# Moving the loads of Wq from SyncE's DMA queue to ScalarE's

**Trace summary.** The page is one execution under the profiler, slowest core; times in us unless marked ns, Lnnn a source line. Parts: engine busy times, 40 slices in busy tenths (PEclk is TensorE's granted clock), DMA queues, the critical chain, the costliest instruction groups (busy, mean ns, idle before and its releaser), DMA issues.

```text
span 129.7 us, 2816 instructions; the slowest of 8 cores (127.0 to 129.7 us)
## 1 busy us (share of the span) xinstructions
PE 117.2 (90%) x1016; PEld 97.8 (75%) x1016; DVE 65.0 (50%) x118; ACT 48.7 (38%) x127; POOL 34.6 (27%) x40
## 2 busy tenths in 40 slices
PE   0089999999999999999999929999999999999991
PEld 0067888577999997989998617987886627999990
DVE  0358680101876987584998897542011088104211
ACT  4132220106346565556178511558567234100000
POOL 5000120000016300050055994599000000692000
PEclk9999999999999999999999995599999999999998
DMA  2999999999898800029100000000000049002231
GB/s 60 229 279 298 315 325 311 318 336 353 287 325 273 274 31 5 0 51 371 83 5 0 0 0 0 0 8 0 5 3 5 0 114 372 27 0 106 96 141 61
DMA packets 4557, 17.73 MB, mean 137 GB/s; under 512 B 862, under 2 KB 1374, under 8 KB 3776
## 3 DMA queue, kind: packets, MB, share of 16 engines
q1 hardware_dynamic: 4544, 17.56, 41.7%
HBM read 16.25 MB, written 1.31 MB: 135 GB/s over the span
## 4 chain that ended last, share of the span: by engine, by line
PE 88%; DVE 4%; DMA 4%; issue 1%; ACT 1%; SPq 0%; DVEq 0%; ACTq 0%
PE PS L737 16%; PE PS L785 14%; PE PS L986 14%; PE PS L926 7%; PE PS L882 6%; PE PS L939 5%; PE PS L949 5%; DMA wq_f<-in_wq 4%; PE PS L895 3%; PE PS L818 3%; PE PS L750 3%; PE PS L859 2%; DVE mpart L567 2%; PE PS L886 1%; PE PS L715 1%; DVE as_ L613 1%
## 5 line engine op out<-in xcount | busy, mean ns | idle before, releaser
L785 PEld LDWEIGHTS PS<-fold,xT 128*128 128x128 f32 x160 | 18.4, 192 | 1.5 <-issue 1.5
L785 PE MATMUL PS<-fold,xT 128*128 128x56 f32 (+1 forms) x160 | 19.1, 276 | 0.0
L567 DVE TENSOR_REDUCE mpart<-PS 98x8 f32<-98x2048 f32 x8 | 18.2, 2273 | 0.3 <-PE PS L818 0.3
L442 ACT ACTIVATE e<-PS 128x784 f32<-128x784 f32 x16 | 12.8, 824 | 11.5 <-PE PS L926 11.5
L737 PE MATMUL PS<-x_hi,wq_hi 128*128 128x512 f32 x25 | 7.8, 449 | 7.0 <-ACT wq_hi L371 7.0
L432 ACT ACTIVATE ex<-PS,neg 128x124 f32<-128x124 f32 x32 | 11.2, 364 | 5.2 <-DVE neg L574 5.1
L340 POOL TENSOR_TENSOR ex<-ex,rinv 128x992 f32<-128x992 f32 x4 | 7.4, 1842 | 21.4 <-DVE rinv L580 21.4
L986 PE MATMUL PS<-wo_hi,oT_hi 128*128 128x320 f32 x40 | 12.5, 312 | 0.0
L986 PE MATMUL PS<-wo_hi,oT_lo 128*128 128x320 f32 x40 | 12.4, 309 | 0.0
L986 PE MATMUL PS<-wo_lo,oT_hi 128*128 128x320 f32 x40 | 12.4, 309 | 0.0
L366 POOL TENSOR_TENSOR xres<-xres,bias 128x640 f32<-128x640 f32 x4 | 6.2, 1575 | 20.4 <-DMA bias<-in_bias 20.4
(11 more groups left out here) (122 smaller groups left out, 211.9 us busy)
## 6 DMA issues: line engine op xcount, KB each, us to landing
xT<-in_xt SPq DMA_DIRECT2D x3, 1280.0 KB, 19.5
wq_f<-in_wq SPq DMA_DIRECT2D x5, 320.0 KB, 7.9
wqT<-in_wqT SPq DMA_DIRECT2D x1, 1600.0 KB, 14.6
wo_f<-in_wout SPq DMA_DIRECT2D x1, 1600.0 KB, 7.3
xT<-in_xt SPq DMA_DIRECT2D x5, 256.0 KB, 7.1
xres<-in_xres SPq DMA_DIRECT2D x1, 1280.0 KB, 6.5
wkca<-in_wkca SPq DMA_DIRECT2D x1, 960.0 KB, 10.4
wk<-in_wk SPq DMA_DIRECT2D x1, 960.0 KB, 17.0
```

The costliest lines, as they stand in the source:

```text
L442: nc.scalar.activation(e[p % E_BUFS].rearrange("p (s n) -> p s n", s=SETS), ps, ACT.Exp, scale=SCALE).then_inc(e_made, 1)
L567: nc.vector.tensor_reduce(mpart[:, :, d], PS[0:NQ, 0:R, :].rearrange("p r (o n) -> p (r o) n", o=2), AX.X, ALU.max)\
L785: last = mul(PS[:, 6 + g % 2, c0:c0 + len(hs) * GW], xT[:, n, j, at:at + P], fold[:, PIECE_AT[j, hs[0]]:PIECE_AT[j, hs[-1]] + 1, :].rearra ...
```

**Starting point.**

| what | value |
|---|---|
| time, median of 3 runs | 130.46 us (130.4 to 130.72) |
| the profiled execution: its time, its span | 131.22 us, 129.7 us |
| spans of the 8 cores | 127.0 to 129.7 us |
| busy share of the span: TensorE matmuls, VectorE, ScalarE, GpSimd | 90%, 50%, 38%, 27% |
| share of TensorE in the chain that ended last; of the DMA of Wq | 88%; 4% |
| SyncE's queue q1 | 17.56 MB, packets busy 41.7% of 16 engines' span |

**Computes.**

```python
query = hidden_states @ Wq                       # [2, 2048, 640] @ [640, 640]
keyt, valt = enc @ Wk, enc @ Wv                  # 124 keys per batch
hs = _mha(query, keyt, valt)
ca_q1 = jnp.einsum('btc,th->bch', ca, Wq_ca)[:, indices, :]
ca_hs1 = _mha(ca_q1, residual, residual)         # keys and values are x itself
ca_q2 = ca_hs1 @ Wq
ca_hs2 = _mha(ca_q2, ca @ Wk_ca, ca @ Wv_ca)
out = (hs + ca_hs2) @ Wout + b_out + residual
```

**Modification.** The five `dma_start` of Wq's slices leave SyncE's loop and become the first instructions of ScalarE, ahead of its wait for `one` and its table load. The semaphores, and the waits on them, stay as they are.

```diff
@@ block.sync @@
             for k in range(KT):
                 sp.dma_start(xT[:, 0, k, :], xt_in[0, :, k, :]).then_inc(xq_in[k], 16)
-                sp.dma_start(wq_f[:, k, :], wq_in[k]).then_inc(wq_s[k], 16)
                 if k == 3:
                     for to, of in ((ident[:, :], ident_in), (masks[:, :], masks_in), (caq[:, :], caq_in), (wcaT[:, :, :], wcaT_in)):
@@ block.scalar @@
             def copy(to, of):
                 return nc.scalar.activation(to, of, ACT.Copy)
 
+            for k in range(KT):
+                act.dma_start(wq_f[:, k, :], wq_in[k]).then_inc(wq_s[k], 16)
             act.wait_ge(one_made, 1)
```

**After the run.** Change in run time: +1.3%.

The kernel became slower: 132.28 us (median of 4 runs, 131.47 to 133.19) against 130.56 us before on the same chip (4 runs, 130.4 to 130.72), a ratio of 1.0133 with a 95% interval of 1.008 to 1.0186. In this document medians are over all executions of a kernel, while ratios leave out those in a second, slower state of the chip. The profiled execution took 132.38 us with a span of 130.8 us, where the one before took 131.22 and 129.7 us.

What follows compares the result with a forecast made beforehand. The prediction took the landing of Wq's first slice, which releases TensorE, to bound the kernel. It counted 0.25 us of gain from earlier issue and nothing for the other moves, giving 130.2 us, range 129.3 to 131.1 us.

Steps and rivals of the forecast that it cites:

- only the landing of Wq's first slice, its slice 0, lies on the path that sets the end: At the start: of all loads the change moves, only this one counts, since TensorE stands still until 7.01 us for it.
- a gain or loss there passes on nearly whole: From TensorE's start to the end: a shift in the landing reaches the time nearly whole, TensorE being the chain for most.
- the second slice of Wq: After the start: wq_hi starts at 8.84 us, its matmuls at 13.27 us, over 3 us of slack after the conversion.
- both first slices would land together: Start loads: x's and Wq's first slices, 576 KB side by side, land together near 5.7 to 6.1 us.
- x would give up its lead: x's first slice loses its lead (4.53 us) at no cost: x_hi takes 0.43 us beside ScalarE's 0.74 us.
- The step that failed: Landing of Wq's first slice beside x's: near 5.7 to 6.1 us, counted as 0.25 us of gain.
- the prediction's rate of 237 GB/s: DMA engines in the first 7 us: 1,078 KB moved while busy for 4.55 us, taken as already the limit.
- The gain from issuing earlier: Wq's first slice issued near 1.06 instead of 1.50 us: some of that 0.44 us gained, counted as 0.25 us.
- ScalarE's table load still ends before the data is there: ScalarE at the start: its table load comes later but ends before Wq's first slice lands, so it counts nothing.
- The rival: x's second slice shares the engines with Wq's first: 256 KB more, 1.1 us, 131.5 us; chance 0.21 for slower by over 0.3%.

Runs made afterwards that it cites:

- run 140: Not a label, 140 counts packets; the run meant: only Wq's first slice moved to ScalarE's queue, against the kernel before; 132.25 us, ratio 1.0113.

**Why the prediction was wrong.**

The prediction was 130.2 us with a range of 129.3 to 131.1 us; 132.28 us was measured, slower by 1.33% (0.8% to 1.86%).

**The main cause.** The first slice of Wq, for which TensorE waits at the start, lands later when it runs through a second queue beside x's first slice than behind it in the same queue: on the slowest core at 7.43 us instead of 6.05 us, and TensorE starts at 8.40 us instead of 7.01 us. Three runs show that the second queue does it, and neither ScalarE as the issuer nor the number of loads that it issues. With that one slice alone on ScalarE's queue, the others left where they were, the kernel took 132.25 us, 1.13% more than before (0.71% to 1.56%). On the slowest core of that run 140 of the slice's 144 packets had begun by 6.0 us and the last only behind 7 us, while SyncE's queue was already handing over slices that nothing waited for (0.45 MB by 6.0 us, of which x's first slice is 0.26 MB). With the first two pairs of slices on ScalarE's queue in their old order, and nothing beside them until the first slice of Wq was there, it took 130.46 us, a ratio of 0.9979 (0.9958 to 1.0). And with the first slice left behind x's and the other four on ScalarE's queue, these had moved 0.99 MB when the first one landed, at 10.64 us on the slowest core, and the kernel took 134.51 us.

**What held.** The prediction said that only the landing of Wq's first slice, its slice 0, lies on the path that sets the end, and that a gain or loss there passes on nearly whole. So it was: the start moved by 1.39 us on the slowest core, the span by 1.1 us (129.7 to 130.8), and the second slice of Wq, converted at 10.60 us and used at 14.48 us, still had 3.9 us of slack. It also said that both first slices would land together, and that x would give up its lead; x's was used at 7.11 us and Wq's at 7.52 us, together but late.

**The step that failed** is the landing time of Wq's first slice beside x's: "side by side, the two first slices are 576 KB as before, and they should land together near 5.7 to 6.1 us". The term that the prediction counted as a gain of 0.25 us was a loss: the slice landed at 7.43 us on the slowest core, 1.38 us later than before. A slice has landed when the last of its packets has, and not when the engines have moved as many bytes as it holds. On the slowest core 595 KB had moved by 5.0 us (119 GB/s x 5 us), as much as both slices together, and the slice was complete 2.4 us later; by 7.0 us the two queues had moved 0.46 and 0.48 MB, some 0.20 and 0.15 MB of it for later slices. The profile before already had the warning: at the prediction's rate of 237 GB/s, which is a mean over 16 engines, 576 KB from the first bytes at 7 - 4.55 = 2.45 us on would be complete at 4.9 us, and the slice landed at 6.05 us. The rate fell too, from 154 to 135 GB/s over the first 7 us on that core. Over all eight cores it did not fall: they moved 137.5 GB/s each in the mean of the first 5 us before, and 138.6 after.

The Trainium skill states, in "DMA: Bandwidth & Descriptors" under "Issuing engines are not separate DMA queues", that DMAs issued by several engines run on the same 16 DMA engines and interleave, and that issuing from several at once saves only the sequencer's time. The trace agrees as to the interleaving (7.11 and 7.52 us for the two first uses); of the saved issuing time nothing reached TensorE.

**The gain from issuing earlier.** The prediction counted 0.25 us for an issue at 1.06 us instead of 1.50 us. The slice was issued at 1.06 us, but TensorE's earliest start on any core was 6.05 us against 5.83 us before, and the mean of the eight 6.96 us against 6.37 us. The claim that ScalarE's table load still ends before the data is there missed on three cores. On core 3 the Exp behind the load ran from 5.08 to 5.28 us, and wq_hi followed at 5.19 us, with no idle time between. These are not the cores that set the time.

**The rival.** The way to a slower kernel that the prediction named, x's second slice taking its share while Wq's first is under way, at 131.5 us and a chance of 0.21 for slower, was the better account. With SyncE held back until Wq's first slice had landed, so that nothing stood behind the two queues' first slices, seven of eight cores started at 6.90 us or earlier, where after the change three started at 7.50 to 8.40 us. With the same hold and a single queue the mean start was 6.18 us against 6.37 us: the second slices do little harm from behind in the same queue. How much of the delay is due to what stands behind and how much to two queues starting together stays open. The first of these runs, traced in an execution of 135.71 us where most took 131.68 to 132.63 us, had one core at 8.00 us; its mean start of 6.62 us is 0.44 us behind that of the single queue with the same hold (0.24 us without that core). And 10 KB alone on the second queue moved the mean start from 6.37 to 6.72 us while its time, a ratio of 1.002 (0.9993 to 1.0046), is not told apart from no change. Why the last few packets of a slice wait so long when two queues flow is not shown.

**What to carry to other kernels.**

Where a kernel begins with a wait for one load, the order within one queue is worth something: what is needed first goes first, and nothing large that is needed later should sit in another queue beside it. The second queue added no bandwidth here (137.5 and 138.6 GB/s per core over the first 5 us); it took away the order. Landing times are read from the consumer's first instruction on the slowest core, not from bytes over rate.

**What the runs showed of the hardware that was not expected.**

With two queues at the start, one core of each pair of neighbours (0 and 1, 2 and 3, 4 and 5, 6 and 7) was late in the traced executions. After the change, in the first 5 us cores 1, 2, 4 and 7 moved 122, 112, 115 and 119 GB/s, and their neighbours 0, 3, 5 and 6 moved 156, 161, 164 and 160; before, all eight lay between 129 and 142. With Wq's first slice alone on ScalarE's queue it was cores 1, 3, 5 and 6 (111, 123, 119 and 119 GB/s) against 156 to 168 on the others, and with slices 1 to 4 of Wq on ScalarE's queue cores 0, 2, 5 and 6 (113 to 125 GB/s) against 157 to 167. So the faster core of a pair gained and the slower lost, with the sum over the cores the same (1,100 GB/s before, 1,109 after), and since the slowest core sets the time, the kernel lost. Which core of a pair it was differed from one traced kernel to the next; what decides it wasn't tried.

Issuing stretched as well: four loads of x took SyncE 2.50 us on core 7 beside ScalarE's five, which took 3.44 us; when ScalarE issued four loads alone, each took 0.38 to 0.45 us on that core. That the second issuer is the reason is not shown: in the kernel before, SyncE alone took 0.38 to 0.43 us for each of its first seven loads and 0.77 us for the eighth.

Holding back later loads is not free: a wait of SyncE for the first slice left the DMA engines idle for the whole microsecond from 5 to 6 us on core 0, and a weight that had come in time before came up to 1.8 us late.
